# Four fused layers on one core: the middle layer's phases moved among the later layers', and its softmax divided after the product with v

### What is the reference?

```python
def attention(q, k, v, mask):                     # layer 2, 16 heads of 16; s = t = 128
    scores = jnp.einsum('bhqd,bhkd->bhqk', q, k) / jnp.sqrt(jnp.float32(HD))
    scores = scores * mask - 10000.0 * (1.0 - mask)
    probs = jax.nn.softmax(scores, axis=-1)
    return jnp.einsum('bhqk,bhkd->bhqd', probs, v)
# layer 2: x = h + attention(self) @ w_ao + b_ao; x = x + attention(cross) @ w_co + b_co; x = x + gelu(x_ln @ w1) @ w2
# layer 1, 16 heads of 8, 256 queries and keys:
attn = jnp.einsum('bhqd,bhdk->bhqk', q * scale, k)
attn = jax.nn.softmax(jnp.where(kv_mask[:, :, None, :], attn, -jnp.inf), axis=-1)
mean = jnp.einsum('bhqk,bhkd->bhqd', attn, v)
ex2  = jnp.einsum('bhqk,bhkd->bhqd', attn, v * v)
std  = jnp.sqrt(jax.nn.relu(ex2 - mean * mean))   # out = instance_norm(x) * std + mean
# layer 0: a linear, softmax-free attention; layer 3: a recurrence over 128 steps with 32 heads of 8, then a small MLP
```

### What does the change do?

In layer 2's attention the exponentials are no longer multiplied by the reciprocal sums. TensorE transposes them as they are. One reciprocal of all 16 row sums per unit (`RR2`, in the order of heads that the product has) is spread by ScalarE over the 256 columns of `RB2`, transposed by TensorE in two blocks and copied by ScalarE to `RBT`; VectorE multiplies the product with v by it on the way to `CT2`, where ScalarE had copied it. All fills are added by GpSimd, two per half. The maxima come out negated from the reduction. The addition of the residual moves behind the maxima of the next half. `AMONG` becomes a list that names, for each phase of B, how many phases of A follow it.

```diff
@@ -61,7 +61,7 @@
 NROW = sum(n for _, n in ROWS.values())
 
 
-CHAIN = {"dve_a": 32, "dve_b": 69, "act_b": 2}
+CHAIN = {"dve_a": 32, "dve_b": 25, "act_b": 2}
 
 
 def four_layers(nc, x, ctxt, kv_mask, self_mask, cross_mask, cols, rows, wa, ww_t, theta_w, wh, wo, w_ff1, w_ff2,
@@ -169,6 +169,8 @@
         PT2 = SM
         HF = AREA_B[:, 2048:4096].rearrange("p (o n) -> p o n", n=T)
         CT2 = AREA_B[:, 4096:4352].rearrange("p (c n) -> p c n", c=2)
+        RB2 = AREA_B[:, 4352:4608].rearrange("p (c n) -> p c n", c=2)
+        RBT = AREA_B[:, 4608:4864].rearrange("p (c n) -> p c n", c=2)
         XM4 = AREA_B[:, 0:2048].rearrange("p (f e n) -> p f e n", f=NF - 1, e=2)
         KV3 = AREA_B[:, 0:2048].rearrange("p (j b n) -> p j b n", j=D3, b=PAIR)
         ST3 = AREA_B[:, 2048:6144].rearrange("p (e j n) -> p e j n", e=2, j=D3)
@@ -186,7 +188,6 @@
         V2 = sb("V2", [P, PAIR, H2, 2 * D2])
         RS2 = sb("RS2", [P, H2])
         RR2 = sb("RR2", [P, H2])
-        MX2 = sb("MX2", [P, H2])
         NMX2 = sb("NMX2", [P, H2])
         SX = sb("SX", [P, 2, T])
         XH = SX
@@ -249,10 +250,11 @@
         qt_ready_dve, qt_ready_act = sem("qt_ready_dve", 2), sem("qt_ready_act", 2)
         kt_ready, v2_ready = sem("kt_ready", 2), sem("v2_ready", 2)
 
-        sc_mm, sc_masked, sc_filled = sem("sc_mm", 8), sem("sc_masked", 8), sem("sc_filled", 8)
+        sc_mm, sc_masked, sc_filled = sem("sc_mm", 8), sem("sc_masked", 16), sem("sc_filled", 16)
         sc_nmax, sc_exp = sem("sc_nmax", 16), sem("sc_exp", 16)
-        p_norm, p_tr, p_out_dve, p_out_act = sem("p_norm", 12), sem("p_tr", 12), sem("p_out_dve", 8), sem("p_out_act", 4)
-        ctx_mm, ct_ready = sem("ctx_mm", 4), sem("ct_ready", 4)
+        p_tr, p_out_dve, p_out_act = sem("p_tr", 12), sem("p_out_dve", 8), sem("p_out_act", 4)
+        rr_ready, rb_tr, rbt_ready = sem("rr_ready", 4), sem("rb_tr", 4), sem("rbt_ready", 4)
+        ctx_mm, ct_ready, rb_ready = sem("ctx_mm", 4), sem("ct_ready", 4), sem("rb_ready", 4)
         ao_mm, res_ready = sem("ao_mm", 4), sem("res_ready", 4)
         ff_mm, ff_act, ff2_mm, x4_ready = sem("ff_mm", 8), sem("ff_act", 8), sem("ff2_mm"), sem("x4_ready")
         xi_ready = sem("xi_ready")
@@ -291,6 +293,11 @@
 
 
 
+        def head_at(slot):
+
+            g, t = slot // 4, slot % 4
+            return 8 * (t // 2) + 2 * g + t % 2
+
         def parts(u):
             return ((half_at(u, 0), 2), (half_at(u, 1), 1), (half_at(u, 1) + 1, 1))
 
@@ -322,21 +329,23 @@
         assert len(set(PHASES_A)) == len(PHASES_A) and len(set(PHASES_B)) == len(PHASES_B)
 
 
-        AMONG = (("pg", "q", ("ln", 0), ("kv", 0)),
-                 ("q", ("s", 0, 0), ("ctx", 0, 0), ("ctx", 0, 1)),
-                 (("s", 0, 0), "norm", ("turn", 1, 0), ("ff", 3)),
-                 ("norm", ("t", 0, 0), ("ff", 3), "ff2"),
-                 (("t", 0, 0), None, "ff2", "fv"))
+        AMONG = ((2, ('ln', 0)), (1, ('hat', 0)), (1, ('exp', 0, 0)), (1, ('norm', 0)), (1, ('turn', 0, 2)),
+                 (2, ('hat', 1)), (1, ('q', 1)), (1, ('score', 2, 0)), (2, ('norm', 2)), (1, ('turn', 2, 0)),
+                 (2, ('turn', 2, 2)), (1, ('ctx', 2, 0)), (1, ('ctx', 2, 1)), (2, ('score', 3, 0)), (1, ('tail', 2)),
+                 (2, ('score', 3, 1)), (1, ('turn', 3, 1)), (3, ('ctx', 3, 0)), (1, ('tail', 3)), (5, ('ln', 2)),
+                 (2, ('hat', 2)), (3, ('ff', 0)), (2, ('ff', 1)), (1, ('ff', 2)), (4, ('ff', 3)), (4, 'ff2'),
+                 (1, ('ln', 3)), (3, 'xi'), (3, 'tx'), (2, ('mix', 0)), (5, ('mix', 2)), (1, 'td1'), (2, 'r3'),
+                 (5, ('spread', 0, 1)), (1, ('spread', 1, 0)), (7, ('spread', 1, 1)), (1, 'sum'), (1, 'bonus'),
+                 (4, 'centre'), (1, 'gvar'), (2, 'og'), (1, ('ln', 4)))
 
         def order():
 
-            after = {}
-            for a0, a1, b0, b1 in AMONG:
-                group = PHASES_A[PHASES_A.index(a0):PHASES_A.index(a1) if a1 else None]
-                first, last = PHASES_B.index(b0), PHASES_B.index(b1)
-                for i, phase in enumerate(group):
-                    after.setdefault(first + i * (last - first) // len(group), []).append(phase)
-            return [x for i, phase in enumerate(PHASES_B) for x in [("B", phase)] + [("A", p) for p in after.get(i, [])]]
+            left, after = list(PHASES_A), {}
+            for n, phase in AMONG:
+                after[phase] = [left.pop(0) for _ in range(n)]
+            assert not left and set(after) <= set(PHASES_B) | {None}
+            return [("A", p) for p in after.get(None, [])] + [
+                x for phase in PHASES_B for x in [("B", phase)] + [("A", p) for p in after.get(phase, [])]]
 
         def walk(**stages):
 
@@ -427,10 +436,11 @@
                 fill = SFILL[:, :] if u < 2 else CFILL[:, u % 2, :]
                 for i in range(2):
                     yield ("score", u, i)
-                    hs = slice(4 * half_at(u, i) + 4, 4 * half_at(u, i) + 8)
-                    pool.wait_ge(sc_masked, due(sc_masked, it, 2 * u + i + 1))
-                    nc.gpsimd.tensor_tensor(SM[:, hs, :], SM[:, hs, :], fill.unsqueeze(1).to_broadcast([P, 4, C]),
-                                            ALU.add).then_inc(sc_filled, 1)
+                    for g in (half_at(u, i), half_at(u, i) + 1):
+                        hs = slice(4 * g, 4 * g + 4)
+                        pool.wait_ge(sc_masked, due(sc_masked, it, 4 * u + 2 * i + g % 2 + 1))
+                        nc.gpsimd.tensor_tensor(SM[:, hs, :], SM[:, hs, :], fill.unsqueeze(1).to_broadcast([P, 4, C]),
+                                                ALU.add).then_inc(sc_filled, 1)
             for f in range(NF):
                 yield ("mix", f)
                 pool.wait_ge(mix_used, due(mix_used, it, f + 1))
@@ -523,11 +533,6 @@
             act.wait_ge(ln_tr, due(ln_tr, it, i + 1))
             nc.scalar.activation(LNT[:, 0, :], PB[:, 0, 0:T], ACT.Identity, bias=cv(b, 0), scale=cv(s, 0)).then_inc(ln_ready_act, 1)
 
-        def act_tail(act, it, u):
-            yield ("tail", u)
-            act.wait_ge(ctx_mm, due(ctx_mm, it, u + 1))
-            nc.scalar.activation(CT2[:, :, :], PB[:, half_at(u, 0), 0:N], ACT.Copy).then_inc(ct_ready, 1)
-
         def act_stage_b(act, it):
             for a in range(2):
                 def keys():
@@ -555,21 +560,25 @@
                     yield from keys()
                 for b in range(PAIR):
                     u = 2 * a + b
-                    if b:
-                        yield from act_tail(act, it, u - 1)
                     for i in range(2):
                         yield ("exp", u, i)
                         for g in (half_at(u, i), half_at(u, i) + 1):
                             act.wait_ge(sc_nmax, due(sc_nmax, it, 4 * u + 2 * i + g % 2 + 1))
                             for h in range(4 * g, 4 * g + 4):
+                                n = head_at(h)
                                 last = nc.scalar.activation(SM[:, h, :], SM[:, h, :], ACT.Exp, bias=NMX2[:, h:h + 1],
-                                                            accum_out=RS2[:, h:h + 1])
+                                                            accum_out=RS2[:, n:n + 1])
                             last.then_inc(sc_exp, 1)
                     yield ("turn", u, 1)
                     act.wait_ge(p_tr, due(p_tr, it, 3 * u + 2))
                     k = half_at(u, 1)
                     nc.scalar.activation(PT2[:, 4 * k:4 * k + 4, :], PB[:, k, :], ACT.Copy).then_inc(p_out_act, 1)
-                yield from act_tail(act, it, 2 * a + 1)
+                    act.wait_ge(rr_ready, due(rr_ready, it, u + 1))
+                    nc.scalar.activation(RB2[:, :, :].rearrange("p c (h d) -> p (c h) d", d=D2),
+                                         RR2[:, :].unsqueeze(2).to_broadcast([P, H2, D2]), ACT.Copy).then_inc(rb_ready, 1)
+                    yield ("ctx", u, 1)
+                    act.wait_ge(rb_tr, due(rb_tr, it, u + 1))
+                    nc.scalar.activation(RBT[:, :, :], PB[:, half_at(u, 0) + 1, N:2 * N], ACT.Copy).then_inc(rbt_ready, 1)
             yield from act_ln(act, it, 2, "ln3_s", "ln3_b")
             for o in range(FF // P):
                 if o % 2 == 0:
@@ -782,6 +791,12 @@
 
             def tail(u):
                 yield ("tail", u)
+                dve.wait_ge(ctx_mm, due(ctx_mm, it, u + 1))
+                dve.wait_ge(rbt_ready, due(rbt_ready, it, u + 1))
+                v.tensor_tensor(CT2[:, :, :], PB[:, half_at(u, 0), 0:N].rearrange("p (c n) -> p c n", c=2), RBT[:, :, :],
+                                ALU.mult).then_inc(ct_ready, 1)
+
+            def residual(u):
                 dve.wait_ge(ao_mm, due(ao_mm, it, u + 1))
                 v.tensor_tensor(X3[:, u % 2, :], X3[:, u % 2, :], PB[:, half_at(u, 0) + 1, 0:N], ALU.add).then_inc(res_ready, 1)
 
@@ -820,7 +835,7 @@
                     values()
                 for b in range(PAIR):
                     u = 2 * a + b
```

(36 more changed lines are left out.)

### What does the profiler show before the change?

One profiled execution on the slowest core, in us unless ns is written; L12 is line 12 of the kernel. 1 busy time (PEld: TensorE's weight loads), 2 busy tenths in 40 slices (PEclk: granted clock), 3 DMA queues, 4 the chain that ended last, 5 costly groups with the idle time before them and its releaser, 6 DMA issues.

```text
span 1046.5 us, 11490 instructions
## 1 busy us (share of the span) xinstructions
PE 684.6 (65%) x3880; PEld 478.7 (46%) x3880; DVE 635.3 (61%) x1249; ACT 352.8 (34%) x930; POOL 89.4 (9%) x84
## 2 busy tenths in 40 slices
PE   5358565657976566468886564757897554557854
PEld 3013454446464354346454453535565344445533
DVE  3471577885375477796356458796437557662373
ACT  2024343334333243433433134333532234433111
POOL 4000010000201010000101001010011001000200
PEclk9998787668698677868798776867889676778886
DMA  3750032000000132000000032000000000000000
GB/s 95 203 202 1 24 72 61 2 1 3 1 1 7 35 72 61 1 3 3 1 1 6 23 80 65 1 3 1 3 1 6 0 11 1 1 0 1 1 0 10
DMA packets 13579, 27.69 MB, mean 26 GB/s; under 512 B 2540, under 2 KB 11788, under 8 KB 12428
## 3 DMA queue, kind: packets, MB, share of 16 engines
q1 hardware_dynamic: 9168, 16.78, 6.7%
q10 hardware_dynamic: 3648, 9.55, 2.5%
q0 software_dynamic: 704, 0.59, 0.3%
HBM read 21.41 MB, written 5.51 MB: 26 GB/s over the span
## 4 chain that ended last, share of the span: by engine, by line
PE 55%; DVE 31%; issue 7%; ACT 4%; DMA 2%; SPq 0%; POOL 0%; ACTq 0%; DVEq 0%
PE PB L1136 6%; PE PB L1150 6%; PE PB L1205 5%; DVE AREA_B L840 4%; DVE MX L831 4%; PE PB L1228 3%; PE PA L1093 3%; PE PB L1214 3%; DVE AREA_B L825 3%; PE PB L1196 3%; PE PA L1079 3%; PE PB L1297 3%; DVE MX L690 2%; PE PA L1054 2%; DVE AREA_B L852 2%
## 5 line engine op out<-in xcount | busy, mean ns | idle before, releaser
L565 ACT ACTIVATE AREA_B<-AREA_B,NMX 128x128 f32<-128x128 f32 x256 | 99.0, 388 | 105.9 <-DVE NMX L832 105.7
L1205 PE MATMUL PB<-ident,AREA_B 128*128 128x128 f32 x256 | 61.2, 417 | 110.0 <-DVE AREA_B L852 110.0
L690 DVE TENSOR_REDUCE MX<-PA 128x2 f32<-128x512 f32 x128 | 83.9, 684 | 43.5 <-PE PA L1054 42.8
L1205 PEld LDWEIGHTS PB<-ident,AREA_B 128*128 128x128 f32 x256 | 51.9, 224 | 116.4 <-DVE AREA_B L852 115.3
L509 ACT ACTIVATE AREA_A<-PA 128x512 f32<-128x512 f32 x128 | 71.2, 594 | 88.8 <-PE PA L1079 87.8
L1054 PE MATMUL PA<-KS,QS 73*128 73x256 bf16 x256 | 63.5, 358 | 41.3 <-DMA QS<-q_parts 18.1
L1079 PE MATMUL PA<-QS,KS 76*128 76x256 bf16 x256 | 52.6, 325 | 12.1 <-ACT AREA_A L509 9.7
L1054 PEld LDWEIGHTS PA<-KS,QS 73*128 73x128 bf16 x256 | 24.5, 117 | 69.5 <-DVE MX L690 35.0
L1196 PE MATMUL PB<-AREA_B 32*128 32x128 f32 x512 | 43.8, 326 | 18.1 <-DVE X L786 17.0
L729 DVE COPY OT<-PA 128x256 f32<-128x256 f32 x32 | 13.5, 421 | 66.6 <-PE PA L1093 66.5
L1136 PE MATMUL PB<-XI,W 128*128 128x256 f32 x64 | 28.8, 628 | 37.4 <-DVE AREA_B L915 24.4
(11 more groups left out here) (223 smaller groups left out, 1398.0 us busy)
## 6 DMA issues: line engine op xcount, KB each, us to landing
KS<-k_parts SPq DMA_DIRECT2D x12, 384.0 KB
QS<-q_parts SPq DMA_DIRECT2D x12, 384.0 KB
k_parts<-AREA_A SPq DMA_DIRECT2D x20, 128.0 KB, 2.4
W<-in_w_ff_dram ACTq DMA_DIRECT2D x2, 1024.0 KB, 12.2
W<-in_w_dram ACTq DMA_DIRECT2D x1, 2048.0 KB, 16.7
q_parts<-AREA_A SPq DMA_DIRECT2D x12, 128.0 KB, 2.4
WH<-in_wh_dram ACTq DMA_DIRECT2D x1, 1536.0 KB, 6.6
CTX<-in_ctxt_dram SPq DMA_DIRECT2D x4, 256.0 KB, 2.8
```

The costliest lines, as they stand in the source:

```text
L565: last = nc.scalar.activation(SM[:, h, :], SM[:, h, :], ACT.Exp, bias=NMX2[:, h:h + 1], accum_out=RS2[:, h:h + 1])
L690: v.tensor_reduce(MX[:, b, :, h], PA[:, u % 3, :].rearrange("p (q k) -> p q k", q=2), AX.X, ALU.max).then_inc(s_max, 1)
L1205: last = tr(PB[:, h // 4, (h % 4) * C:(h % 4 + 1) * C], SM[:, h, :], ident[:, :])
```

### How long did it take before?

| | |
|---|---|
| time, median of three (us) | 1046.53 |
| profiled execution: its time, its span (us) | 1048.29, 1046.5 |
| TensorE matmul busy (us, share) | 684.6, 65% |
| VectorE busy | 635.3, 61% |
| ScalarE busy | 352.8, 34% |
| GpSimd busy | 89.4, 9% |
| mean granted TensorE clock | 0.786 of full speed |
| chain that ended last | TensorE 55%, VectorE 31%, issue 7%, ScalarE 4% |

### What was expected?

No engine was taken as full in layer 2's attention; a serial chain set its time. 1046.5 - 42 (shorter attention chain) - 5 (remaining small effects) gave about 1000 us, range 978 to 1027.

### Did it help?

Run time went down by 8.9%.

The changed kernel takes 952.16 us (four runs, 949.61 to 956.64) against 1045.03 us for the kernel before (four runs): the ratio is 0.9115, 95% interval 0.9064 to 0.9165. The forecast was 1000 us with a range of 978 to 1027. The direction was right; the gain is twice the forecast.

What follows compares the result with a forecast made beforehand.

Steps and rivals of the forecast that it cites:

- the new places of layer 1's phases: Layer 1's (stage A's) phases among the later layers' in merged trips: worth a few us either way.
- the shorter chain of a unit: Layer 2's attention: a unit about 3.3 us shorter; after the residual's cost, 5.3 us per pair, 10.6 per trip.
- the residual in front of its second scores: Second unit of a pair: second-half scores wait for the residual, now behind the maxima, taking back some 1.3 us.
- The fills on GpSimd: Layer 2's attention: all fills on GpSimd gain nothing; a half still takes about 4.1 us.
- The division behind the product: Layer 2's attention: transposes no longer wait for the division; the last end near 11.1 us, not 14.8.
- 42 us over four trips: Layer 2's attention: the gain of 10.6 us per trip, counted in all four trips.
- The sign: Whole kernel: faster by over 0.5% with chance 0.90, within 0.5% 0.05, slower 0.05.
- the amount of work that leaves VectorE: Layer 2's attention: some 19 us per trip leave VectorE, not all of it on the path.
- the earlier start of the transposes: Layer 2's attention: first eight heads transposed once their exponentials are done; before, transposes began 11.1 us after the scores.
- The expected lower clock: Granted clock: a lower one takes some gain back, no size given (0.71 in the last attention against 0.78).
- The rival that crowded heads would stand on the chain: Merged trips: stage A's heads crowded into later phases cost 17 us per trip, ending near 1052 us; slower, chance 0.05.

### Why was the prediction half of the gain?

**The main cause, missed.** The prediction took the new places of layer 1's phases among the later layers' as worth "a few us either way". They are the main cause: with the new order alone and the old attention the kernel took 975.9 us beside 1045.0 before, 69 of the 93 us. With the new attention but the order new only up to layer 1's second maxima it took 1002.7 us, so the second part of the order, which packs layer 1's second scores, exponentials and products, up to seven in a group, behind fewer phases of layer 3, is worth 50.5 us, and the first part 44 (1047.0 us with the new attention and nothing of the new order). The prediction gave this term no sum, and looked for the change's effect in layer 2's attention, where the arithmetic changed. Layer 3's arithmetic did not change, and its stretch of a merged trip went from 77.9 to 64.9 us, and the rest of the trip behind it from 24.8 to 20.8. The attention's own stretch went from 115.5 to 98.6 us; over the three merged trips that is 52 us, of which the order alone gives 25.

**How the order does it, as far as the traces show.** In layer 3's stretch TensorE's idle time fell from 14.6 to 9.4 us, and its busy time for about the same matmuls from 63.3 to 55.5 us, at a granted clock of 0.92 instead of 0.82. The clock has two levels here, 2.4 GHz (1.00) and 1.2 GHz (0.50). TensorE was busy at the lower one for 22.5 us before and for 7.0 after, and half of that difference is the whole 7.8 us. Windows of the kernel before, in which layer 3's mixing matmuls over 32 partitions alternate with layer 1's scores, and then of the kernel after around the same mixing matmuls:

```profile
core 0: us, PE busy (x) PEld busy (x) DVE busy (x) ACT busy (x) POOL busy (x), PEclk, DMA share, GB/s
507.00:510.00 3.00, 2.85 (x6) 1.54 (x7) 0.10 (x1) 0.12 (x1) 0.00 (x0) 0.50 0.03 5
510.00:517.00 7.00, 7.00 (x55) 3.75 (x57) 2.89 (x7) 3.67 (x8) 2.53 (x2) 0.99 0.00 0
517.00:527.00 10.00, 10.00 (x44) 4.53 (x40) 2.34 (x6) 2.87 (x6) 3.79 (x3) 0.50 0.00 0
527.00:535.00 8.00, 8.00 (x56) 5.63 (x47) 2.29 (x6) 2.07 (x4) 0.00 (x0) 0.99 0.01 2
```

```profile
459.00:461.00 2.00, 2.00 (x16) 0.87 (x18) 1.43 (x4) 1.32 (x3) 0.00 (x0) 0.50 0.04 8
462.00:472.00 10.00, 10.00 (x93) 5.38 (x90) 3.89 (x10) 4.96 (x10) 3.53 (x3) 1.00 0.00 0
```

Before, 44 matmuls filled ten microseconds at half clock; after, 93 did at full clock (another mix, with more of layer 1's products). TensorE had been busy without a gap for seven microseconds when the clock fell before. Four mixing matmuls of one shape in the kernel before, ahead of that fall, and four behind it:

```profile
515.13 1.13 PE L1248 MATMUL PB<-TX,MW 32*128 32x256 f32 x4
...
517.98 2.07 PE L1248 MATMUL PB<-TX,MW 32*128 32x256 f32 x4
```

That the clock is a cause of time, and not only a sign of it, was shown where stage B runs alone: 24 matmuls per trip added in TensorE's waits, with nothing else changed, raised the clock there from 0.85 to 1.00 and from 0.77 to 0.87 and made two stretches 2.2 and 2.8 us shorter. In the merged trips the same matmuls made the kernel slower (in all 0.972 of the time before, against 0.9596 without them), so which property of the order keeps the clock up stays open.

The Trainium skill, "TensorE: Matmul & The Clock Gate", section "What's actually happening", says that activity releases a throttle which is otherwise on. The rise in the last trip agrees with it; the fall at 517 us in the kernel before came with TensorE's instructions back to back, so the busy share that a profile shows does not tell by itself which level is granted.

**The attention, too large by itself.** The prediction took 10.6 us per trip from the shorter chain of a unit. In the last trip, where the attention runs alone, the trip went from 198.9 to 195.6 us: 3.3 us. (With the new order and the old attention it took 196.3 us, so part of these 3.3 us may be chance.) A first unit takes 15.0 us from scores to scores instead of 16.6, not 3.3 us less, for two reasons: the last transposes end 12.2 us after the scores began, because the first mask starts only 1.2 us into them, which the sum left out; and the product with v, in two pieces with the two added transposes between, ends 2.9 us behind them instead of about 1.9. The second unit of a pair, from which the prediction took 1.3 us for the residual in front of its second scores, gained nothing (19.5 us from its scores to its output projection, 19.6 before). The residual was not the reason: its second scores begin 5.6 us after the first instead of 5.1, and its last transposes still end at 14.8 us instead of 16.6. What took the gain back is the product with v, which ends 4.1 us behind the transposes instead of 2.5, at about the same clock (0.54, and 0.57 before): the two added transposes take 0.7 us, and the two pieces of the product 3.7 us instead of 2.6 in one. Why the pieces take longer is not shown. And the two parts of the change were judged the wrong way round. The fills on GpSimd, with the negated maxima, were to gain nothing; with them alone added to the new order the four units of the last trip took 67.0 us instead of 70.6, and the last exponentials of a first unit ended 11.1 us after its scores began instead of 12.1. The division behind the product was to gain all; with it and the residual's move added as well, the four units took 69.3 us.

**The attention, wrong in the merged trips both ways.** The prediction added 42 us over four trips whatever the order, and said that the fills gain nothing. With the old order the new attention gains nothing at all: 1047.0 us, ratio 1.0018 (0.9982 to 1.0055). Its trace shows 37.5 us less idle time on TensorE in the attention of the three merged trips, and 34.3 us more busy time, because TensorE worked at half clock for 160.5 us of it instead of 96.3. With the new order it is worth 24 us, and the fills are most of that: one of the two fills of a half put back on VectorE costs 27 us (979.2 against 952.2 us), and both fills on GpSimd with the old division bring about 14 us of the 24. The prediction compared one half's length with nothing else on VectorE; in a merged trip layer 1's maxima of 0.68 us share VectorE with it, and the fill took VectorE 1.26 us where a product of the same size took 0.69. Under the new order the added work at half clock was 22 us instead of 64, for 45.6 us less idle time, and so the gain stayed. Why the clock holds better there is not settled.

The Trainium skill, "GPSIMD Engine Reference", section "1. Specifications", says that GpSimd contends with VectorE instructions that have two SBUF inputs. The traces agree: the fill took 1.26 us on VectorE while GpSimd's ran, and a product of the same shape 0.69; and in the kernel with the new order alone a multiplication over 128x1024, both inputs in SBUF, took 2.05 us where it began while GpSimd worked and 1.22 or 1.23 us elsewhere.

**What held.** The sign; the amount of work that leaves VectorE (19 us per trip forecast, 157.0 to 135.7 us in a merged trip measured); the earlier start of the transposes (TensorE's idle time ahead of them in a merged trip's two attentions went from 26.7 to 9.1 us). The expected lower clock came in part: in the attention of the three merged trips TensorE worked at half clock for 119 us instead of 96, which gives back about 11 us, but in layer 3's stretches for 27 us instead of 68, and a merged trip as a whole runs at 0.81 instead of 0.78. The rival that crowded heads would stand on the chain did not hold: the feed-forward's stretch, which got more of layer 1's phases, is 3.5 us longer, and the stretches on both sides of it gave back more.

### What carries over to other kernels?

Where two independent stages share fixed instruction streams, the places at which one is cut into the other can be worth more than any arithmetic: price every stretch of the merged trip, also those whose code does not change, and look there at both the waits and the granted clock. A part that runs alone (here the last trip) shows what a change of arithmetic is worth by itself, if it is compared with more than one kernel that has the same code there (198.9 and 196.3 us here), and a change that frees an engine should be measured together with the order that can use it: 0 us under one order, 24 us under the other. A mean clock over the whole span (0.786 to 0.771) can move the other way from the clock of the stretches that matter (0.78 to 0.81), and it differs by more than that between executions of one kernel (0.750 to 0.801 before the change, at times of 1040 to 1053 us). What is read for a stretch is how long TensorE was busy at either level.

### What did the hardware show that was not expected?

- TensorE's granted clock fell from 1.00 to 0.50 with its instructions back to back (at 517 us before, for ten microseconds; for 14 us in the kernel with added matmuls), in a stretch of matmuls over 32 to 128 partitions. Four mixing matmuls took 2.07 us there instead of 1.13.
- Added matmuls made a stretch of the last trip shorter (22.1 to 19.9 us) by raising the clock from 0.85 to 1.00.
- Removing waits can be undone by the clock: with the new attention in the old order TensorE had 37.5 us less idle time and 34.3 us more busy time in the attention of the merged trips, and the kernel took the same time (1047.0 against 1045.0 us).
- The clock accounts for the whole difference in TensorE's busy time: in layer 3's stretch it was busy for 63.3, 60.6 and 55.5 us in three kernels, and with the time at half clock counted by half for 52.0, 52.6 and 52.0.
- A VectorE multiplication with two SBUF inputs took 2.05 us where it began while GpSimd worked, and 1.22 or 1.23 us elsewhere.
- The first 130 us ran at a clock of 0.62 to 0.68 in five traces (0.65 after the change) and 0.91 or 0.92 in three (0.91 before), and stage A alone took 119 us both before and after.
